# Cross-attention and a routed FFN in one program: router and scatters run pair by pair inside attention, shared expert tiles around the routed ones

**Profile.** One profiled execution on the slowest core, in us unless ns is written; L12 is line 12 of the kernel. 1 busy time (PEld: TensorE's weight loads), 2 busy tenths in 40 slices (PEclk: granted clock), 3 DMA queues, 4 the chain that ended last, 5 costly groups with the idle time before them and its releaser, 6 DMA issues. The chain is left out here.

```text
span 1539.9 us, 29996 instructions
## 1 busy us (share of the span) xinstructions
PE 1479.0 (96%) x8979; PEld 1335.5 (87%) x8979; DVE 1118.5 (73%) x2414; ACT 954.6 (62%) x2330; POOL 951.0 (62%) x981
## 2 busy tenths in 40 slices
PE   8999999999999999999999999999999999976795
PEld 6889899998989898989999898989898998965695
DVE  5786877777776868687776767686868778757575
ACT  4766666666666666666666666666666666644373
POOL 4676666666575656666666657565666667448442
PEclk9999999999999999999999999999999999987898
DMA  5111111111011100111111101110011111053223
GB/s 145 39 42 40 41 40 40 40 40 40 20 40 40 40 31 30 39 40 40 40 40 40 40 20 40 40 40 32 30 38 40 40 40 41 1 118 103 59 66 95
DMA packets 34616, 70.29 MB, mean 46 GB/s; under 512 B 2816, under 2 KB 24192, under 8 KB 34576
## 3 DMA queue, kind: packets, MB, share of 16 engines
q1 hardware_dynamic: 32560, 65.59, 13.4%
q0 software_dynamic: 2016, 4.19, 0.8%
HBM read 62.30 MB, written 7.47 MB: 45 GB/s over the span
## 5 line engine op out<-in xcount | busy, mean ns | idle before, releaser
L294 POOL TENSOR_SCALAR probs<-probs,small 128x500 f32<-128x500 f32 x672 | 449.7, 687 | 455.8 <-DVE small L575 442.3
L485 ACT ACTIVATE probs<-S,small 128x500 f32<-128x500 f32 x672 | 450.7, 674 | 425.2 <-DVE small L588 425.2
L563 DVE TENSOR_TENSOR pT_lo<-turned,pT_hi 125x512 fp32r<-125x512 f32 x672 | 441.5, 685 | 222.9 <-ACT pT_hi L499 222.8
L586 DVE TENSOR_REDUCE small<-S 128x1 f32<-128x500 f32 x672 | 450.0, 678 | 100.8 <-PE S L314 100.8
L499 ACT ACTIVATE pT_hi<-turned 125x512 fp32r<-125x512 f32 x672 | 377.4, 602 | 44.7 <-PE turned L350 42.5
L350 PEld LDWEIGHTS turned<-ident,probs 128*125 128x125 f32 x2688 | 327.4, 187 | 13.1 <-issue 1.4
L350 PE MATMUL turned<-ident,probs 128*125 128x128 f32 x2688 | 331.5, 273 | 1.2 <-DVE pT_lo L563 1.2
L333 PE MATMUL Ups<-pT_hi,ctx_hi 125*128 125x512 f32 (+1 forms) x768 | 282.2, 367 | 1.0 <-issue 0.8
L312 PE MATMUL S<-ctxT_hi,A_hi 128*128 128x500 f32 x672 | 280.1, 417 | 1.7 <-POOL A_lo L229 1.7
L335 PE MATMUL Ups<-pT_hi,ctx_lo 125*128 125x512 f32 (+1 forms) x768 | 279.9, 364 | 0.0
L334 PE MATMUL Ups<-pT_lo,ctx_hi 125*128 125x512 f32 (+1 forms) x768 | 279.3, 364 | 0.0
(11 more groups left out here) (205 smaller groups left out, 1381.1 us busy)
## 6 DMA issues: line engine op xcount, KB each, us to landing
raw<-ctxT SPq DMA_DIRECT2D x32, 750.0 KB
raw<-ctx SPq DMA_DIRECT2D x32, 750.0 KB
gu_raw<-guT SPq DMA_DIRECT2D x9, 352.0 KB, 3.8
x_by_slot<-shared_rows SPq DMA_DIRECT2D x1, 2310.0 KB, 14.9
xs<-x_by_slot SPq DMA_DIRECT2D x8, 264.0 KB, 3.3
d_raw<-dT SPq DMA_DIRECT2D x9, 192.0 KB, 3.9
shared_rows<-y_by_choice SPq DMA_DIRECT2D x6, 256.0 KB, 4.5
x1T<-xT SPq DMA_DIRECT2D x1, 896.0 KB, 8.3
```

The costliest lines, as they stand in the source:

```text
L294: nc.gpsimd.tensor_scalar(pr[:, c], pr[:, c], rec_sum[:, n % 2:n % 2 + 1], 1.0, ALU.mult, ALU.mult).then_inc(norm_done, 1)
L485: nc.scalar.activation(probs[n % 2][:, t * THIRD:t * THIRD + THIRD], S[:, t, 0:THIRD], ACT.Exp, bias=neg_max[:, n % 2:n % 2 + 1], accum_ou ...
L563: nc.vector.tensor_tensor(pT_lo[half][:, c, r], turned[q][0:KP, :, :], pT_hi[half][:, c, r].bitcast(F32), ALU.subtract).then_inc(lo_done, 1)
L586: nc.vector.tensor_reduce(part_max[:, t:t + 1], S[:, t, 0:THIRD], AX.X, ALU.max).then_inc(pmax_done, 1)
```

**Timings so far.**

| | before |
|---|---|
| median of 3 runs | 1543.56 us (1543.02 to 1543.8) |
| the profiled execution's own time | 1541.62 us |
| its span | 1539.9 us |
| granted TensorE clock, mean | 0.982 of full speed |
| TensorE matmul busy | 1479.0 us (96%) |
| TensorE weight loads busy | 1335.5 us (87%) |
| VectorE busy | 1118.5 us (73%) |
| ScalarE busy | 954.6 us (62%) |
| GpSimd busy | 951.0 us (62%) |

**Reference program.**

```python
def attn(x, context):                      # x is layer-normed
    q, k, v = x @ Wq.T, context @ Wk.T, context @ Wv.T      # 16 heads of 64
    attn = softmax(q @ k^T * 64**-0.5)
    return concat_heads(attn @ v) @ Wo.T + bo

def ffn(xf):                               # xf is layer-normed, 1792 x 128
    shared = (silu(xf @ sg.T) * (xf @ su.T)) @ sd.T         # hidden size 352
    probs = softmax(xf @ gate_w.T)                          # 8 experts
    topw, topi = top_k(probs, 2); topw = topw / (topw.sum(-1) + 1e-20)
    routed = sum over experts e of ffn_e(xf) * (weight of e for the token, or 0)
    return shared + routed

x = x + attn(layernorm(x), ctx_1024)
x = x + ffn(layernorm(x))
```

**Change tried.** There is one block instead of two. For pair k-1 the following runs inside the steps of pair k, and partly of pair k+1, on 112 token rows: the residual, the second layer norm (its reciprocal root by three Newton rounds on GpSimd), a transpose, the router's logits and softmax, the choice of two experts, the ranks with a running count (`carry`), and the two scatters. The rows go to a memory area with 14 tiles of room for each expert, so that no expert's base has to be known; a small table at the end gives each of the 35 routed tiles its expert and its row. x1 goes to memory pair by pair and comes back as the start of the output sums, which replaces the transposing product of x1T. The output projection has U as the stationary side and writes token rows. The FFN's tiles lie over attention's in memory, with seven buffers for raw weights instead of three, and weights are loaded in the last steps of attention. The order of the 49 tiles becomes 9 shared, 35 routed, 5 shared.

```diff
+AHEAD = 9
+CHAIN = 19
+NEWTON = 3
-RAW = 3
+RAW = 7
-GROUPS = [range(g, min(g + 4, TQ)) for g in range(0, TQ, 4)]
+GROUPS = (range(0, 4), range(4, 8), range(8, 11), range(11, 14))
...
+        def routed(i):
+            return i - AHEAD if AHEAD <= i < AHEAD + SL else None
+        def shared(i):
+            return i if i < AHEAD else i - SL
...
         @block.sync
+                if not first(k):
+                    sp.wait_ge(x1_ready, k)
+                    sp.dma_start(x1_dram[slot(k - 1), :], x1_row[:]).then_inc(x1_stored, 16)
+                    sp.dma_start(x_res[:], x_tok[slot(k), :]).then_inc(res_loaded, 16)
...
+            sp.wait_ge(pv_done, 2 * (B - 1))
+            sp.wait_ge(ctx_split, B)
+            for e in range(RAW):
+                load_weights(e)
...
+            sp.wait_ge(experts_ready, 2)
+            sp.wait_ge(xs_sent, 32 * PAIRS)
+            for r in range(SL):
...
+                sp.dma_start(xs_sb[r % XB][:], xs_dram[bass.ds(row, P), :]).then_inc(xs_loaded[r % XB], 16)
...
         @block.gpsimd
+            def deviation(q):
+                held(r_var_ready, 2 * q + 2)
+                for n in range(NEWTON):
+                    nc.gpsimd.tensor_scalar(r_term[:], r_rstd[:], r_rstd[:, 0:1], r_half[:, 0:1], ALU.mult, ALU.mult).then_inc(r_term_made, 1)
+                    held(r_term_made, NEWTON * q + n + 1)
+                    nc.gpsimd.tensor_scalar(r_rstd[:], r_term[:], 1.5, r_rstd[:, 0:1], ALU.add, ALU.mult).then_inc(r_rstd_ready, 1)
+                    held(r_rstd_ready, NEWTON * q + n + 1)
+            def scatter(q):
+                pool.wait_ge(xs_cleared, 32 * (TQ + 1))
+                pool.wait_ge(ids_copied, 2 * q + 2)
+                pool.wait_ge(weights_ready, q + 1)
+                held(slots_ready, q + 1)
+                for c in range(2):
+                    pool.indirect_dma_start(out=xs_dram, out_offset=bass.IndirectOffsetOnAxis(ap=slot_at[:, c:c + 1], axis=0),
+                                            in_=xw[:, c, :], in_offset=None).then_inc(xs_sent, 16)
...
             def step(k, n):
+                if n == 4 and after_two(k):
+                    scatter(k - 2)
+                if n == 5 and not first(k):
+                    residual(k - 1)
+                if n == 9 and not first(k):
+                    deviation(k - 1)
+                if n == 10 and not first(k):
+                    second_row(k - 1)
+                if n == 12 and not first(k):
+                    keep(k - 1)
...
         @block.tensor
             def output(k):
...
-                    mm = nc.tensor.matmul(misc[:, 0:PT].rearrange("p (u q) -> p u q", u=2), Fw[:, h, :],
-                                          U[:, :, h * NQ:h * NQ + NQ], start=(h == 0), stop=(h == HEADS - 1))
+                    mm = nc.tensor.matmul(misc[0:PT, 0:D], U_of(h), Fw[:, h, :],
+                                          start=(h == 0), stop=(h == HEADS - 1))
+            def turn_x2(q):
+                pe.wait_ge(x2_ready, q + 1)
+                nc.tensor.transpose(misc[:, X2AT:X2AT + PT], xw[:, 0, 0:D], ident[0:PT, 0:PT]).then_inc(x2_turned, 1)
+            def logits(q):
+                pe.wait_ge(x2T_copied, q + 1)
...
+                nc.tensor.matmul(misc[0:PT, LGAT:LGAT + E], x2T[:], gate_w[:], start=True, stop=True).then_inc(logit_made, 1)
+            def ranks(q):
+                pe.wait_ge(sel_ready, q + 1)
...
+                nc.tensor.matmul(misc[0:PT, RKAT:RKAT + E], tri_r[:], sel[:], start=True, stop=True)
+                nc.tensor.matmul(misc[0:PT, TOAT:TOAT + E], ones_r[:], sel[:], start=True, stop=True).then_inc(rank_made, 1)
...
+                if n == 10 and not first(k):
+                    turn_x2(k - 1)
+                if n == 11 and not first(k):
+                    logits(k - 1)
+                if n == 1 and after_two(k):
+                    ranks(k - 2)
-            turns(pe, step, 8)
+            turns(pe, step, 5)
...
         @block.scalar
+                if n == 11 and not first(k):
+                    x2_columns(k - 1)
+                if n == 13 and not first(k):
+                    exponential2(k - 1)
...
         @block.vector
-                if n == 8 and not first(k):
-                    dve.wait_ge(y_made, k)
...
+                if not first(k) and n in (8, 9, 12, 13):
+                    {8: add_residual, 9: normalise_rows, 12: shift, 13: choose_first}[n](k - 1)
+                if after_two(k) and n < 3:
+                    (choose_second, weigh, slots)[n](k - 2)
+            def link(q, c, ins):
+                ins.then_inc(chain, 1)
+                dve.wait_ge(chain, CHAIN * q + c)
+            def select(q, c, source, j):
+                link(q, c, nc.vector.tensor_reduce(tops[:, j:j + 1], source, AX.X, ALU.max))
+                link(q, c + 1, nc.vector.scalar_tensor_tensor(out=best[:], in0=source, scalar=tops[:, j:j + 1], in1=prefer[:],
+                                                              op0=ALU.is_equal, op1=ALU.mult))
+                link(q, c + 2, nc.vector.tensor_reduce(place[:], best[:], AX.X, ALU.max))
+                link(q, c + 3, nc.vector.tensor_scalar(sel12[:, j, :], best[:], place[:, 0:1], None, ALU.is_equal))
+            def choose_first(q):
+                dve.wait_ge(exp2_done, q + 1)
+                link(q, 5, nc.vector.reciprocal(r_rec[:], r_sum[:]))
+                link(q, 6, nc.vector.tensor_scalar(prob[:], r_exp[:], r_rec[:, 0:1], None, ALU.mult))
+                select(q, 7, prob[:], 0)
```

More of the change, by code:

```diff
@@ L72, in need, with room, build_kernel @@
         eng.wait_ge(sem, value)
-def build_kernel(nc, x_tok, xT, ctx, ctxT, wq, wk, wv, woT, bo, gate_wT, guT, dT, out):
-    with ExitStack() as life:
+def room(*widths):
+    return sum(-(-w // 8) * 8 for w in widths)
+def build_kernel(nc, x_tok, ctx, ctxT, wq, wk, wv, woT, bo, gate_wT, guT, dT, out):
+    with ExitStack() as st:
         def sb(stack, name, shape, dt=F32):
@@ L83, in sem @@
         def sem(name):
[L84 to L107, removed]
@@ L109, in attention @@
         part_sum = small[:, 8:14].rearrange("p (u t) -> p u t", u=2)
-        bo_col = small[:, 14:15]
-        half_a_bytes = 2 * KC * HALF_TILES[0] * P * 4
+        ctxT_hi, ctxT_lo, ctx_hi, ctx_lo, A_hi, A_lo = ([None, None] for _ in range(6))
+        with ExitStack() as early:
+            G = sb(early, "G", [P, HEADS, P])
+            A_raw = sb(early, "A_raw", [P, 2, NQ, HEADS])
+            ctxT_hi[0], ctxT_lo[0] = (sb(early, n, [P, M], F32R) for n in ("ctxT_hi0", "ctxT_lo0"))
+            A_hi[0], A_lo[0] = (sb(early, n, [P, ROWS], F32R) for n in ("A_hi0", "A_lo0"))
+            ctx_hi[0], ctx_lo[0] = (sb(early, n, [KP, KC, D], F32R) for n in ("ctx_hi0", "ctx_lo0"))
+            raw = sb(early, "raw", [P, KC * D])
@@ new lines, in build_kernel @@
+        y_part = [sb(st, f"y_part{i}", [P, D]) for i in range(2)]
+        xh, xl = ([sb(st, f"{n}{i}", [P, P], F32R) for i in range(2)] for n in ("xh", "xl"))
+        y_sb = [sb(st, f"y_sb{i}", [P, D]) for i in range(YB)]
+        sb(st, "pad_late", [P, room(M, M, ROWS, ROWS) - room(HID, HID, *6 * (NC3 * P,), D, D, P, P, P, P, *YB * (D,))])
+        with ExitStack() as turned_last:
+            probs = [sb(turned_last, f"probs{u}", [P, M]) for u in range(2)]
+        xs_sb = [sb(st, f"xs{i}", [P, ROW]) for i in range(XB)]
@@ L132, in attention @@
         misc = ps(st, "misc", [P, 512])
+        turned_flat = [t[:].rearrange("p a b -> p (a b)") for t in turned]
+        gate = [S[:, 0, :], S[:, 1, :]]
+        up = [S[:, 2, :], turned_flat[0]]
+        turned_h = turned_flat[1:3]
+        acc = Ups
+        turned_x = misc
         raw_loaded, raw_free = sem("raw_loaded"), sem("raw_free")
@@ L144, in attention @@
+        y_sent = [sem(f"y_sent{i}") for i in range(YB)]
+        y_loaded, added, out_ready, stored = [sem(f"y_loaded{g}") for g in range(len(GROUPS))], sem("added"), sem("out_ready"), sem("stored")
         loaded_qk = [sem(f"loaded_qk{n}") for n in range(AEV)]
@@ L154, in turns @@
         def turns(eng, step, last):
-            for n in range(STEPS):
-                step(0, n)
-            with eng.Fori(1, PAIRS - 1) as k:
+            for n in range(2 * STEPS):
+                step(n // STEPS, n % STEPS)
+            with eng.Fori(2, PAIRS - 1) as k:
                 for n in range(STEPS):
@@ L182, in half_of, with by_head, after_two, slot @@
             return (0, i) if i < HALF_TILES[0] else (1, i - HALF_TILES[0])
+        def by_head(tile):
+            return tile[:].rearrange("p (q h) -> p q h", h=HEADS)
+        def after_two(k):
+            return not (isinstance(k, int) and k < 2)
+        def slot(q):
+            return bass.ds(q * PT, PT)
+        def routed(i):
+            return i - AHEAD if AHEAD <= i < AHEAD + SL else None
+        def shared(i):
+            return i if i < AHEAD else i - SL
+        def y_count(r):
+            return 16 * (r // YB + 1)
+        def x_count(r):
```

(210 more changed lines are left out.)

809 lines of the change are left out of this document (307 added, 502 removed).

**Effect.** Run time went up by 6.2%.

| | before | after |
|---|---|---|
| median | 1543.29 us (1542.79 to 1543.8, 4 runs beside those of after) | 1638.07 us (1636.76 to 1640.19, 4 runs) |
| profiled span | 1539.9 us | 1634.8 us |
| TensorE matmul busy | 1479.0 us (96%) | 1557.9 us (95%) |
| VectorE busy | 1118.5 us (73%) | 1205.9 us (74%) |
| GpSimd busy | 951.0 us (62%) | 1000.8 us (61%) |

The kernel became slower: the ratio is 1.0615, with an interval of 1.0597 to 1.0634. The forecast was 1514 us.

A forecast was written before the change was run, and what follows sets the result against it. In attention TensorE alone was taken to set the pace, so added work is paid in full; the FFN was the slack stage. 53 us saved less 24 us paid gave net 29 us faster: 1514 us, between 1489 and 1536 us.

The forecast's parts named there:

- 53 us won in the FFN: FFN, the slack stage: shared tiles start where the transposes did; 120 us for 173, 53 us saved.
- 24 us paid in attention: Attention: added work on TensorE, GpSimd and VectorE taken as 1.5 us a pair, 24 us for 16 pairs.
- chains on VectorE: Attention: some thirty small chained VectorE operations a pair beside its 0.68 us maxima; it has room, but not for bursts.
- TensorE's added small products: Attention: TensorE gets one transpose and three small products a pair, about 0.8 us.
- The scatters on GpSimd: Attention: two scatters (2.5 us) ahead of subtraction and normalisations, 8 us in a step of 6; some 0.7 us reaches TensorE.
- The rival that was named: Attention: router chains and scatters hold back maxima and normalisations, 4 us a pair, 64 us, ending at 1555 us; slower: chance 0.10.
- The term that was too small: FFN before the first routed tile: 9 shared tiles (19 us), then an estimated 8 us of waiting.
- From there to the end: FFN from the first routed tile: the other 40 tiles take 84 us, and 9 us remain after them.

**Why the prediction was wrong.**

The forecast was 29 us faster (1514 us), as 53 us won in the FFN less 24 us paid in attention. Measured was 95 us slower (1638.07 against 1543.29 us).

**The main cause.** Attention pays 8.5 us a pair of batches, 127.7 us from its first maximum to its last, where 1.5 us a pair (24 us) had been put down. The step that failed is this term, in two places. The turned-round output projection had no part in it, and it is the largest single loss. The small work that runs inside attention was priced by the count and the free-running length of its instructions, and not by what each of them waits for there. Four edits to the changed kernel, taken together, bring it from 1638.07 to 1526.25 us, and so put names to 112 us of attention's loss (their single gains come to 113 us). They price the causes and aren't a usable kernel: one of them multiplies the wrong columns, one leaves out accuracy.

- Output projection, 43.6 us (1594.5 us with that alone changed). The forecast has no term for it. The stationary side (the operand that is loaded into TensorE before the other streams through) is now U, and it is read with a step of sixteen elements, and a load so read took 285 ns against 177 ns from neighbouring columns. With 32 loads a pair this is TensorE's time in full, 11.56 against 8.92 us in that step. The Trainium skill, *SBUF — State Buffer*, section "Door 1: The DMA port swizzle", says that SBUF is built of 16-byte lines and that each access to a new line pays, so that four float32 elements is as far as one may step for free. The trace agrees in kind: a step of 64 bytes made the load 1.6 times as long (285 / 177). Whether a step of 16 bytes would be free, no run here shows.
- The wait for the reciprocal root, 30.4 us (1607.66 us with one Newton round instead of three). VectorE stood 2.0 us in one step of each pair (22.4 us in 11 waits) until GpSimd's six short, chained instructions were done. The forecast knew of chains on VectorE, but had not followed the one that goes from VectorE to GpSimd and back inside two steps.
- VectorE blocked by GpSimd: 26.4 us with the write of the two weights and the product that picks the slot made short (1611.68 us; the step of the weights fell from 7.06 to 5.36 us, that of the product only from 6.61 to 6.57), and 13 us more, from 1539.21 to 1526.25 us, once the cast behind that product was made short too. Instructions on 2 to 16 elements took 1.8 to 2.03 us and ended within 0.04 us of GpSimd's 2.1 to 3.4 us subtractions; the weights and the cast, written as one element at a time, took 0.15 to 0.21 us beside the same subtractions.

**What bounds the kernel there.** The forecast took TensorE alone to set the pace: in the kernel before it was busy 999.89 of 1000 us. That is half of the truth. VectorE was busy 743 of these 1000 us, and it stands in a loop with TensorE: scores, maximum, exponential, next scores. When its own small work and waits bunch in one step, VectorE sets that step: of the 14 steps of a pair, counted from 0, steps 1, 2, 8 and 9 grew by 0.9 to 1.6 us each, with two small products of 0.25 us in step 1 as the only new work on TensorE. In the changed kernel TensorE stood idle 31 of 1000 us. Step 8 kept its length in every run, 6.36 us against 5.42. VectorE goes through seven small instructions of the residual and the layer norm there, from 619.9 to 621.6 us in one pair, and comes to the next maxima that much later; no run took them out.

**TensorE's added small products**, put at 0.8 us a pair, are busy 1.0 us a pair in the changed kernel. That fits: with the four edits a pair takes 84.6 us against 83.36, and the 1.2 us left hold them and all the rest.

**The scatters on GpSimd**, from which 0.7 us a pair was expected, cost less: two steps later, where GpSimd has no tensor to split, the kernel took 1631.95 us, 6 us less. The sum of GpSimd's work in that step (8 us in a step of 6) was right, but the step stayed at 6.33 us against 6.31, and the one behind it gave back 0.17 us a pair when the scatters moved. Only in the last pair did they hold TensorE up as forecast: there the step behind them fell from 9.04 to 5.46 us.

**The rival that was named** (chained router steps on VectorE and the scatters on GpSimd hold back several steps of every pair, 4 us a pair, 64 us paid, 1555 us) had the right kind for VectorE's part and half the size. A slower kernel was given one chance in ten, and no row had been read that tells the price. Two rows of the kernel before hint at it. They are VectorE's in the FFN, 1388 to 1404 us, where GpSimd splits weights without a pause (start us, us, engine line):

```profile
1388.28 1.59 DVE L1070 TENSOR_TENSOR r_best<-r_rest,r_top 128x112 f32<-128x112 f32 x1
...
1393.43 1.64 DVE L1091 TENSOR_TENSOR r_total<-r_top 128x14 f32<-128x14 f32 x1
```

Fourteen elements a row in 1.64 us, on an engine that reduces 500 in 0.68 us, is a blocked instruction: it ends at 1395.07 and GpSimd's subtraction at 1395.05. In the FFN the chain that ended last ran over GpSimd's splitting there, and not over VectorE; inside attention the same kind of instruction stands ahead of the next maxima.

**The FFN**, from which 53 us were expected, gave 39.1 us, counted from the end of the last output projection (the forecast counted from 0.7 us later), of which the last pair's slower end took back 6.6. The order of the tiles did what was meant: shared tiles first, routed tiles behind them, five shared tiles at the end to cover the way to memory. The term that was too small is the stretch up to the first routed tile, 38 us (1500.6 to 1538.6) against 27. The chain that ended last runs there for 5.2 us over the last pair's residual and Newton rounds, and from 1512.8 to 1532.7 over VectorE, which finishes that pair's router between the tiles; TensorE's granted clock is 0.83 of full speed (1493 to 1538 us). What each of these costs wasn't tried. From there to the end it was 96.2 us against 93.

The blocking itself is the rule of the Trainium skill, *SBUF — State Buffer*, section "Who interferes with whom": VectorE's copies, casts and `tensor_scalar` in their two-port modes, and its instructions with two SBUF inputs while GpSimd's reads SBUF, meet GpSimd's at an exclusive lock, and "the other **fully blocks** (not throttle)"; a `tensor_reduce` never contends. This case's traces agree: beside GpSimd's subtractions a two-element `tensor_scalar` took 2.03 us, a two-element cast 1.81 us and a product of two SBUF tensors 1.99 us; a sum with one input in PSUM took 0.17 us and a reduction 0.17 us. The one-element forms took 0.15 and 0.20 us there.

**What to carry to other kernels.**

Work moved into a stage that one engine fills is priced step by step, by what it waits for there: here a second engine with a quarter of its time free still set a step when some 2 us fell in one, and a hop to another engine and back inside a step was charged in full. Tiny VectorE instructions beside long GpSimd ones are better with an input in PSUM or in one-element or reducing forms, all of them in a row, since the block goes to the next one that is open to it. When the operands of a product change places, look at the step with which the new stationary side is read.

**What the runs showed of the hardware that was not expected.**

- A stationary load of 112 float32 columns takes 177 ns from neighbouring elements and 285 ns with a step of sixteen. ScalarE's copy that writes with such a step (448 elements a row) takes 986 ns against 565 ns before; whether that cost the kernel time wasn't tried.
- The gains of three separate edits (the columns, the two instructions, the Newton rounds) added up to within 1.5 us: 100.4 us singly, 98.9 us together, although each changes how two engines of one loop meet.
- A VectorE instruction of one element a row beside a GpSimd subtraction isn't blocked (0.15 and 0.20 us), one of two elements is (1.81 and 2.03 us).
